# The opening of layer 0's attention: maxima of the first head group from fp32 queries and keys, rotation of batch 1 on GpSimd and ScalarE, stacks fetched by head groups

**Profile.** One profiled execution on the slowest core, in us unless ns is written; L12 is line 12 of the kernel. 1 busy time (PEld: TensorE's weight loads), 2 busy tenths in 40 slices (PEclk: granted clock), 3 DMA queues, 4 the chain that ended last, 5 costly groups with the idle time before them and its releaser, 6 DMA issues.

```text
span 499.6 us, 7520 instructions
## 1 busy us (share of the span) xinstructions
PE 429.0 (86%) x2675; PEld 250.7 (50%) x2675; DVE 293.3 (59%) x666; ACT 234.2 (47%) x445; POOL 111.3 (22%) x137
## 2 busy tenths in 40 slices
PE   2868989999887998867796897899999999888886
PEld 1412223334232573363443554699889977673544
DVE  1788778886823554753675591266346633963662
ACT  1311567776677534714563364344365354523240
POOL 7201111111110110001451131166246524321000
PEclk9955799999799999996887598799999999799999
DMA  6284714300011000570068300000000000000000
GB/s 181 85 195 129 152 45 106 64 2 1 3 28 32 0 2 1 159 168 17 4 193 167 60 3 3 1 0 1 1 3 1 0 1 1 0 2 0 1 21 22
DMA packets 27378, 23.17 MB, mean 46 GB/s; under 512 B 13926, under 2 KB 25598, under 8 KB 26766
## 3 DMA queue, kind: packets, MB, share of 16 engines
q1 hardware_dynamic: 27342, 22.70, 18.7%
HBM read 17.23 MB, written 5.24 MB: 45 GB/s over the span
## 4 chain that ended last, share of the span: by engine, by line
PE 57%; DVE 10%; DMA 7%; ACT 6%; issue 5%; SPq 3%; ACTq 0%; DVEq 0%
PE ps L957 8%; PE ps L949 8%; PE ps L520 6%; DMA KS<-parts_layer 6%; PE ps L510 4%; PE ps L490 3%; PE ps L937 2%; PE ps L831 2%; SPq L344 2%; PE ps L884 2%; PE ps L742 2%; ACT PT L1641 1%; PE ps L652 1%; PE ps L669 1%; PE ps L638 1%
## 5 line engine op out<-in xcount | busy, mean ns | idle before, releaser
L1641 ACT ACTIVATE PT<-ps 128x512 f32<-128x512 f32 x128 | 69.9, 601 | 54.0 <-PE ps L510 53.9
L1075 DVE TENSOR_REDUCE negm<-ps 128x1 f32<-128x512 f32 x128 | 81.1, 682 | 20.1 <-PE ps L490 19.9
L490 PE MATMUL ps<-KS,QS 72*128 72x512 bf16 x128 | 57.3, 455 | 8.3 <-DMA KS<-parts_layer 8.0
L1904 POOL TENSOR_TENSOR late<-late 128x544 f32<-128x544 f32 (+1 forms) x36 | 41.8, 1163 | 75.3 <-ACT late L1766 75.3
L949 PE MATMUL ps<-late 128*128 128x136 f32 x384 | 54.0, 285 | 0.9 <-DVE late L1475 0.8
L510 PE MATMUL ps<-QS,KS 75*128 75x512 bf16 x128 | 50.3, 408 | 3.8 <-DMA QS<-negT 2.1
L949 PEld LDWEIGHTS ps<-late 128*128 128x128 f32 x384 | 49.7, 195 | 3.8 <-DVE late L1475 3.4
L1766 ACT ACTIVATE late<-ps 128x544 f32<-128x544 f32 x48 | 29.9, 624 | 44.4 <-PE ps L949 44.4
L957 PE MATMUL ps<-late 128*128 128x136 f32 (+1 forms) x288 | 41.2, 286 | 2.8 <-DVE late L1464 2.8
L1464 DVE SCALAR_TENSOR_TENSOR late<-ps,late 128x544 f32<-128x544 f32 (+1 forms) x36 | 22.9, 636 | 35.2 <-ACT late L1766 35.0
L957 PEld LDWEIGHTS ps<-late 128*128 128x128 f32 x288 | 38.5, 198 | 6.3 <-DVE late L1464 4.9
(11 more groups left out here) (246 smaller groups left out, 722.4 us busy)
## 6 DMA issues: line engine op xcount, KB each, us to landing
QS<-parts_layer SPq DMA_DIRECT2D x6, 360.0 KB
KS<-parts_layer SPq DMA_DIRECT2D x6, 360.0 KB
parts_layer<-early SPq DMA_DIRECT2D x16, 128.0 KB, 2.9
parts_layer<-QS SPq DMA_DIRECT2D x8, 160.0 KB, 1.8
parts_layer<-early SPq DMA_DIRECT2D x8, 160.0 KB, 1.9
QS<-parts_layer SPq DMA_DIRECT2D x3, 384.0 KB
KS<-parts_layer SPq DMA_DIRECT2D x3, 384.0 KB
QS<-parts_layer SPq DMA_DIRECT2D x3, 288.0 KB
```

The costliest lines, as they stand in the source:

```text
L490: mm(bank(m % 3), QS0[b][0:PROD, h, tile(u % NT)], KS0[b][0:PROD, h, :], start=True, stop=True).then_inc(S["smax_ps"], 1)
L1075: v.tensor_reduce(negm[:, g % 2, u:u + 1], bank(m % 3), AX.X, ALU.max, negate=True).then_inc(S["smax_done"], 1)
L1641: f(PT[:, k % 2 * 4 + n % GH, :], bank(3 + n % 3), ACT.Exp, scale=MAPS).then_inc(S["exp_done"], 1)
L1904: g_.tensor_tensor(Fl[l][:, :, at:WA], Wl[l][:, :, at:WA], W2l[l][:, :, at:WA], ALU.subtract).then_inc(S["f_ready"], 1)
```

**Starting point.**

| what | before |
|---|---|
| median of 3 runs (lowest, highest) | 499.05 us (494.98, 505.79) |
| profiled execution, its own time | 501.37 us |
| its span | 499.6 us |
| granted TensorE clock, mean | 0.904 |
| busy: PE, DVE, ACT, POOL | 429.0, 293.3, 234.2, 111.3 us |
| 0 to 29.4 us: PE busy, clock, DMA share | 13.82 us, 0.93, 0.49 |
| 29.4 to 46.5 us | 15.39 us, 0.50, 0.60 |
| 46.5 to 64 us | 15.43 us, 0.74, 0.70 |
| 64 to 193 us | 118.99 of 129 us, 0.97, 0.12 |

**Task.**

```python
y = einsum('bnh,boh->bno', x, weight[subject]) + bias[subject]
q, k, v = split(y @ w_qkv.T, 3)            # to 16 heads of 8
q = q * cos + rotate_half(q) * sin         # rotate_half also reorders the 8 features
k = k * cos + rotate_half(k) * sin
attn = softmax(einsum('bhqd,bhkd->bhqk', q, k) / sqrt(8))
x = x + (attn @ v) @ w_out.T + b_out
...
```

**Modification.** In layer 0, the maxima of head group 0 of batch 0 are computed by sixteen fp32 products of the rotated queries and keys, 8 rows each, in place of sixteen products of stacks. For that the features are ordered so that head j of a group has its 8 rows within partitions 32j to 32j+31. GpSimd takes over the residuals of the split of both batches and the rotation of batch 1, from copies that ScalarE makes; VectorE keeps the rotation of batch 0. The stacks are fetched in four groups of heads for both batches (24 DMAs for a batch, before: 12 and 6), in the order 1, 0, 2, 3 for batch 0; the write of batch 1's parts comes after the rows of group 0, its fetch after the rows of group 1. `s_max` starts 22 units ahead of `scores` and grows to 28; the transpose for group 1 comes at unit 10 instead of 6. The inputs are loaded batch by batch, and ScalarE runs one small activation before it waits for inputs. The addition of the output bias moves behind the split of group 1.

```diff
-LAG = 28
+LAG, MORE = 22, 6
...
             load(ids[0:1, 0:6], a["ids"], S["ld_ids"])
-            load(xT[:], a["xT"].rearrange("b h t -> h b t"), S["ld_in"])
+            load(xT[:, 0], a["xT"][0], S["ld_in"])
+            load(wqk[:], a["wqkT"].rearrange("n h o -> h n o"), S["ld_qkv"])
             sp.wait_ge(S["ld_ids"], 16)
             subj = [sp.value_load(ids[0:1, b:b + 1], min_val=0, max_val=7) for b in range(B)]
             one = lambda ap, i: ap[bass.ds(i, 1)]
                 load(b0[:, b:b + 1], one(a["b0"], subj[b]).rearrange("s h -> h s"), sem)
             load_subject(0, S["ld_in"])
-            load(wqk[:], a["wqkT"].rearrange("n h o -> h n o"), S["ld_qkv"])
             load(cos[:], a["cos"], S["ld_qkv"])
             load(sin[:], a["sin"], S["ld_qkv"])
-            load_subject(1, S["ld_qkv"])
-            load(wv[:], a["wvT"], S["ld_qkv"])
+            load(xT[:, 1], a["xT"][1], S["ld_second"])
+            load_subject(1, S["ld_second"])
+            load(wv[:], a["wvT"], S["ld_second"])
             load(ident[:], a["ident"], S["ld_res"])
...
                 for w in range(i, PARTS if n % 2 == 0 else WINDOW, PARTS):
-                    sp.dma_start(dram[n, w].rearrange("d h t -> (d h) t"), src[:, i, 0:dram.shape[-1]]
-                                 ).then_inc(S["parts_out"][n], 16)
+                    dst = dram[n, w].rearrange("d h t -> (d h) t") if layer else \
+                        dram[n, w].rearrange("v d j t -> j (v d) t")
+                    sp.dma_start(dst, src[:, i, 0:dram.shape[-1]]).then_inc(S["parts_out"][n], 16)
...
                 for k in range(PARTS):
                     w = 0 if n % 2 == 0 else k
+                    src = dram[n, w:w + PARTS, :, heads].rearrange("i d h t -> (i d) h t").rearrange("r h t -> r (h t)") if layer \
+                        else dram[n, w:w + PARTS, heads.start // GH].rearrange("i d j t -> i d (j t)")
                     sp.dma_start((QS if n % 2 == 0 else KS)[k * R:(k + 1) * R, b, heads.start * width:heads.stop * width],
-                                 dram[n, w:w + PARTS, :, heads].rearrange("i d h t -> (i d) h t").rearrange("r h t -> r (h t)")
-                                 ).then_inc(done, 16)
+                                 src).then_inc(done, 16)
...
             send(0, 0, parts0)
-            fetch(0, 0, slice(0, GH), S["first_heads"])
-            fetch(0, 0, slice(GH, H), S["stacks_in"][0])
-            send(1, 0, parts0)
+            for g in (1, 0, 2, 3):
+                fetch(0, 0, slice(GH * g, GH * g + GH), S["heads_in"][g])
             def neg_rows(g):
...
             neg_rows(0)
-            fetch(1, 0, slice(0, H), S["stacks_in"][1])
+            send(1, 0, parts0)
             neg_rows(1)
+            for g in range(NG):
+                sp.wait_ge(S["heads_in"][g], STACK_IN)
+                fetch(1, 0, slice(GH * g, GH * g + GH), S["heads_in"][g])
             for b in range(B):
...
+            def turned(b, n, bk):
+                return mm(bank(bk), wqk[:, n, :], y0T[:, b, :], start=True, stop=True)
+            def values0(b, bk):
+                for t in range(NT):
+                    r = mm(ps[:, bk, tile(t)], y0T[:, b, tile(t)], wv[:], start=True, stop=True)
+                r.then_inc(S["v_ps"], 1)
...
+            def direct_max(pair):
+                t = pair // 2
+                if pair >= 2:
+                    pe.wait_ge(S["smax_done"], 2 * pair - 2)
+                for j in (pair % 2 * 2, pair % 2 * 2 + 1):
+                    rows = slice(32 * j, 32 * j + HD)
+                    mm(bank(j), qk[rows, 0, tile(t)], qk[rows, 1, 0:T], start=True, stop=True).then_inc(S["smax_ps"], 1)
             pe.wait_ge(S["ld_in"], 48)
             condition0(0)
-            pe.wait_ge(S["ld_qkv"], 96)
-            for b in range(B):
-                pe.wait_ge(S["y0_ready"], b + 1)
-                for n in range(4):
-                    if 5 * b + n == 8:
-                        pe.wait_ge(S["rot_cos"], 2)
-                    mm(bank((5 * b + n) % 8), wqk[:, n, :], y0T[:, b, :], start=True, stop=True).then_inc(S["qk_ps"], 1)
-                if b == 0:
-                    condition0(1)
-                if b == 1:
-                    pe.wait_ge(S["rot_cos"], 2)
-                for t in range(NT):
-                    r = mm(ps[:, (5 * b + 4) % 8, tile(t)], y0T[:, b, tile(t)], wv[:], start=True, stop=True)
-                r.then_inc(S["v_ps"], 1)
...
+            pe.wait_ge(S["ld_qkv"], 48)
+            pe.wait_ge(S["start_copy"], 1)
+            for n in range(4):
+                turned(0, n, n).then_inc(S["qk_ps"], 1)
+            pe.wait_ge(S["ld_second"], 64)
+            condition0(1)
+            values0(0, 4)
+            pe.wait_ge(S["rot_done"], 2)
+            for pair in range(2 * NT):
+                direct_max(pair)
+                if pair == 0:
+                    pe.wait_ge(S["start_copy"], 2)
+                if pair < 4:
+                    if pair == 3:
+                        pe.wait_ge(S["vaug_ready"], 1)
+                    turned(1, pair, (5, 7, 6, 4)[pair]).then_inc(S["qk_ps"], 1)
+                if pair == 4:
+                    pe.wait_ge(S["start_copy"], 3)
+                    values0(1, 5)
...
             def s_max(m):
                 g, u = m // UN, m % UN
                 b, h = g // NG, g % NG * GH + u // NT
-                if m == 0:
-                    pe.wait_ge(S["first_heads"], stack_in(0))
-                elif u == 0 and g in (1, NG):
-                    pe.wait_ge(S["stacks_in"][b], stack_in(0))
-                if m == 0:
-                    pe.wait_ge(S["rot_cos"], 8)
-                    pe.wait_ge(S["vaug_ready"], B)
-                if m >= 3:
-                    pe.wait_ge(S["smax_done"], m - 2)
+                if u == 0:
+                    pe.wait_ge(S["heads_in"][g % NG], STACK_IN * (b + 1))
+                pe.wait_ge(S["smax_done"], m - 2)
                 mm(bank(m % 3), QS0[b][0:PROD, h, tile(u % NT)], KS0[b][0:PROD, h, :],
...
             pe.wait_ge(S["ld_res"], 96)
-            for m in range(LAG):
+            pe.wait_ge(S["start_copy"], 6)
+            pe.wait_ge(S["vaug_ready"], B)
+            neg_t(0)
+            sent_max = LAG
+            for m in range(UN, sent_max):
                 s_max(m)
-                if m == UN + 1:
-                    neg_t(0)
             for n in range(G * UN + UN):
                 g, u = n // UN, n % UN
                 if n < G * UN:
                     scores(n)
-                if n + LAG < G * UN:
-                    s_max(n + LAG)
-                if u == 6 and g + 1 < G:
+                for m in range(sent_max, min(n + 1 + LAG + min(MORE, n // 4), G * UN)):
+                    s_max(m)
+                    sent_max = m + 1
+                if u == (10 if g == 0 else 6) and g + 1 < G:
                     neg_t(g + 1)
...
-            for n in range(4):
-                b = n // 2
+            for n in range(2):
                 dve.wait_ge(S["qk_ps"], 2 * n + 2)
-                bk = [(5 * b + 2 * (n % 2) + k) % 8 for k in range(2)]
                 if n >= 1:
                     dve.wait_ge(S["rot_done"], n)
-                if n >= 2:
-                    dve.wait_ge(S["part_c"], n - 1)
-                v.tensor_tensor(rot[:, 0, :], bank(bk[0]), cos[:], ALU.mult).then_inc(S["rot_cos"], 1)
-                v.tensor_tensor(rot[:, 1, :], bank(bk[1]), sin[:], ALU.mult).then_inc(S["rot_cos"], 1)
-                dve.wait_ge(S["rot_cos"], 2 * n + 2)
-                v.tensor_tensor(qk[:, n % 2, 0:T], rot[:, 0, :], rot[:, 1, :], ALU.add).then_inc(S["rot_done"], 1)
-                if n % 2 == 1:
-                    for m in (n - 1, n):
-                        rest(m, qk[:, m % 2, 0:T], res[:, m % 2, 0:T], parts[:, m, :, 0:T])
-                    for m in (n - 1, n):
-                        last_part(m, res[:, m % 2, 0:T], parts[:, m, :, 0:T], S["part_c"])
+                v.tensor_tensor(rot[:, 0, :], bank(2 * n), cos[:], ALU.mult)
+                step(v.tensor_tensor(rot[:, 1, :], bank(2 * n + 1), sin[:], ALU.mult))
+                v.tensor_tensor(qk[:, n, 0:T], rot[:, 0, :], rot[:, 1, :], ALU.add).then_inc(S["rot_done"], 1)
+            def direct_max(m):
+                dve.wait_ge(S["smax_ps"], m + 1)
+                u = m % GH * NT + m // GH
+                v.tensor_reduce(negm[:, 0, u:u + 1], bank(m % GH), AX.X, ALU.max, negate=True).then_inc(S["smax_done"], 1)
...
-            for m in range(LAG):
+            for m in range(UN):
+                direct_max(m)
+            neg_copy(0)
+            sent_max = LAG
+            for m in range(UN, sent_max):
                 s_max(m)
-                if m == UN:
-                    neg_copy(0)
             for n in range(G * UN + UN):
                 g, u = n // UN, n % UN
-                if n + LAG < G * UN:
-                    s_max(n + LAG)
-                if u == 6 and g + 1 < G:
```

(150 more changed lines are left out.)

**Effect.** The edit cost 9.3% of the run time.

The changed kernel takes 545.33 us (544.0 to 546.0, 4 runs), the kernel before 499.76 us in the same comparison: 1.0933 times the time, 95% interval 1.0875 to 1.099. It is slower by 45.6 us.

The account below looks back on a forecast made before the run. Bound by a relay, parts to DRAM and back as stacks, not an engine: group 1 would start 9 us earlier, part given back in the queue before group 2, leaving 4 to 5 us; predicted 494.5 us, range 488 to 501.

Parts of the forecast that it names:

- the price of a fetch: In layer 0's stack fetches: 24 issues at 0.39 us each; for batch 1 that was 9.4 us in the queue.
- the first score at 41 us: At group 0's start: the fetch and its data hold the rows back, so the first score comes at 41, 6 us earlier.
- that of the third group at 71 to 72: At group 2's start: batch 1's fetch and twelve weight loads delay its rows, giving 71 to 72 against 76.1 before.
- its terms for the latter, 49, 2, 1.9, 14 and 3.4: For group 2's start: transpose near 49, split 2, rows 1.9, issues 14, landing 3.4, together about 71 to 72 us.
- the maxima were to end near 32 us: In group 0's direct maxima: rotated keys at 18 us, products and reductions end near 32, the split near 34.
- the scores to take 0.39 us each: In the first groups: with TensorE kept busy, scores take 0.39 instead of 0.63 us; group 1 starts near 54.5.
- The products of a pair do overlap: In group 0's direct maxima: sixteen small products overlap in pairs, with an fp32 product costing 0.92 us.
- The way to a loss that the prediction named: Sixteen products don't overlap and run at half pace, 1.7 us each; maxima end near 53, kernel about 509 us.
- batch 1's fetch and the loads give time back at the third group: Between the rows of groups 1 and 2: 24 issues (9.4 us) and twelve loads (some 5 us) in one queue.
- the sign: For the whole kernel: faster; by over 2% 0.13, within 2% 0.82, slower by over 2% 0.05.

**Why the prediction was wrong.**

**The main cause.** The change made the kernel 45.6 us slower (545.33 against 499.76 us) because its layout by head groups gave the DMAs of layer 0's parts access patterns with a small outermost axis, 3 in the fetch and 4 in the write, and because 24 such fetches a batch stand in SyncE's queue ahead of the small rows that each group of scores waits for. The fetch ran at a DMA share of 0.19, 3 of 16 engines (three packets under way at once, never more than four), and 72 GB/s, against 0.76 and 162 GB/s for a fetch of the kernel before. With nothing but the axes of the DRAM tensor put in another order, so that the outermost ones are 16 and more, the time fell to 523.37 us: 22 us, about half the loss, by the patterns. With batch 1's stacks also fetched in 6 DMAs instead of 24 it was 512.74, 10.6 us for the queue, and with the rows of group 2 put ahead of twelve weight loads 508.38, a step that is not clear of noise. From the other side, the kernel before with only its fetch given an outermost axis of 3 took 532.32 us, 32.7 more, without any of the change's other work.

**The step that failed** was the price of a fetch. The prediction put "24 issues at 0.39 us" and their data into the sum, by the issues of the kernel before, and took the first score at 41 us and that of the third group at 71 to 72 (its terms for the latter, 49, 2, 1.9, 14 and 3.4, add up to 70.3, a slip that changes nothing). It had seen that this queue stands ahead of the rows, but priced it with another access pattern's cost. An issue took 0.70 us and more, the data went at 72 GB/s: 2.36 MB a batch (24 times 96 KB) is 33 us at that rate, an estimate that fits the first score at 63.51, 34 us after the first fetch at 29.55. The stretch that was to cost 9.4 us for batch 1's issues and 5 us for the loads took 20.3 and 12.1 us, and the third group started at 116.6. The diff shows the patterns (`i d (j t)`, `j (v d) t`), and the prediction gave them no term.

**The second error** was one of size: the maxima were to end near 32 us, and the scores to take 0.39 us each, with TensorE kept busy. In the profile of the changed kernel the maxima were transposed at 42.27, since TensorE was at 1.2 GHz from 20 us on, and it stood idle for 17.85 us before the first score, which took 0.59. The late maxima did not decide the first score. That is shown by the profile of the kernel with the axes reordered, batch 1's stacks in six fetches and the rows of group 2 ahead of the loads: there the direct products ran at 2.4 GHz, the transposition came at 33.57, nearly as forecast, and the first score still only at 47.80, when the 24 issues ahead of its rows were through.

**What was right.** The products of a pair do overlap: a pair took 1.13 us, a single fp32 product of 128 rows 1.12. The way to a loss that the prediction named (products one after the other at half pace, 509 us) was therefore taken by half only: the half pace came (2.08 us a pair from 23 us on), the products still overlapped. It was also right that batch 1's fetch and the loads give time back at the third group; but that group started 45 us later than forecast (116.62), and so the sign was wrong.

**What stays open.** With all these edits, and the rows of group 0 written after twelve fetches instead of 24, the kernel took 507.77 us, and the 1.3% that are left (1.0133, interval 1.002 to 1.0246) are not separated. Its profile shows 6.6 us of waits for rows (2.1 in the kernel before) and 1.2 GHz in part of the first groups; neither was taken away by itself. The mean granted clock goes with the time: the shortest run of that kernel, 500.87 us, had 0.918, the others that count in the ratio 0.902 to 0.908 at 506.2 to 507.93 us; which of the two follows from the other isn't shown. The share of the write and that of the fetch were not parted in the changed kernel by runs, only in the kernel before, where they cost at most 12.1 and 32.7 us. The traces give a hint: the first fetch was issued at 29.55 us in the changed kernel, behind its write, and at 23.85 with the axes reordered.

**What to carry to other kernels.**

When a layout is changed, write down the access patterns of every DMA that touches it, outermost axis first: here an outermost axis of 3 left 13 of 16 DMA engines idle, and the sign was a DMA share that stayed near a few sixteenths (0.19 with 3, 0.26 with 4) while the queue was never empty. Where one queue carries both bulk data and small rows that an engine waits for, count what is issued ahead of the rows, at the issue cost of those very patterns; making the producer of the rows faster brought nothing here while that queue was the longer way (maxima 8.7 us sooner than in the changed kernel, the first score no sooner than in the kernel before). Splitting a transfer so that its first part comes sooner multiplies the issues for everything behind it.

**What the runs showed of the hardware that was not expected.**

- The issue of a DMA from SyncE cost more with a third axis in its pattern: mostly 0.38 to 0.45 us with two axes (96 KB and 384 KB alike), 0.70 to 0.71 with three axes of which the outermost is 3 (runs of 4 and of 16 KB alike), 0.78 to 0.80 with three axes and an outermost one of 12 or more (runs of 1 KB and of 4 KB and more alike). The Trainium skill's page "DMA: Bandwidth & Descriptors", section "Issuing engines are not separate DMA queues", says that the sequencer's time to start a DMA "is usually small relative to the DMA itself"; here, in the changed kernel with its axes reordered, 24 issues 0.80 us apart set the pace at a DMA share of 0.40, so for these transfers of 96 KB it was not small.
- A small transfer behind bulk on few engines waited for it: the rows of group 0, three DMAs of 4 KB, took 12.58 us after their issue by the chain of the changed kernel, and 1.70 with the axes reordered. The chain's columns are start, duration, what:

```profile
50.79 12.58 DMA QS<-negT
```

```profile
44.97 1.70 DMA QS<-negT
```

- The same opening ran its direct products at 2.4 GHz in one profile (17 to 31 us, clock 1.00). In the four others the granted clock fell to 1.2 GHz between 19 and 23 us, in the changed kernel while the profile counts TensorE busy throughout:

```profile
20.00:36.00 16.00, 16.00 (x34) 5.32 (x34) 5.15 (x8) 3.00 (x7) 9.41 (x8) 0.50 0.23 78
```

What decided between the two levels no run here shows.
